# Expert pairs, reordered attention, a folded MLP, and a time mix whose exponents come from one difference

**Trace summary.** One profiled execution on the slowest core, in us unless ns is written; L12 is line 12 of the kernel. 1 busy time (PEld: TensorE's weight loads), 2 busy tenths in 40 slices (PEclk: granted clock), 3 DMA queues, 4 the chain that ended last, 5 costly groups with the idle time before them and its releaser, 6 DMA issues. The chain is left out here.

```text
span 7250.4 us, 179381 instructions
## 1 busy us (share of the span) xinstructions
PE 6187.3 (85%) x63491; PEld 3811.4 (53%) x63491; DVE 4766.1 (66%) x9521; ACT 3330.0 (46%) x6232; POOL 3049.3 (42%) x3036
## 2 busy tenths in 40 slices
PE   7799999998879888889887666669999999999998
PEld 2366666665446666666544222235555555555555
DVE  2476666676446666666645799966666666666666
ACT  4444444445764444444477566633333333333333
POOL 6433333331003333333300687755555555555555
PEclk7799999999989999999999888879999999999999
DMA  3100000000000000000000000000000000000000
GB/s 38 24 1 1 1 1 1 1 1 2 0 9 1 2 1 1 1 1 1 2 0 0 2 1 1 1 11 8 8 8 6 8 8 8 8 6 8 8 8 9
DMA packets 19752, 37.73 MB, mean 5 GB/s; under 512 B 6114, under 2 KB 11074, under 8 KB 18976
## 3 DMA queue, kind: packets, MB, share of 16 engines
q0 software_dynamic: 6336, 5.69, 1.1%
q1 hardware_dynamic: 12768, 22.48, 1.0%
HBM read 14.99 MB, written 13.16 MB: 4 GB/s over the span
## 5 line engine op out<-in xcount | busy, mean ns | idle before, releaser
L1695 POOL TENSOR_TENSOR moe_acc<-moe_acc,moe_scaled 128x512 f32<-128x512 f32 x816 | 1041.5, 1276 | 1111.9 <-DVE moe_scaled L1628 1080.1
L504 POOL TENSOR_TENSOR scores<-scores,rmax 128x392 f32<-128x392 f32 x768 | 648.9, 845 | 1905.4 <-DVE rmax L771 1905.4
L663 ACT ACTIVATE pt<-pt_ps 98x512 f32<-98x512 f32 x1024 | 613.0, 599 | 1485.0 <-PE pt_ps L581 1479.7
L1518 ACT ACTIVATE moe_hidden<-moe_phid,moe_b 128x512 f32<-128x512 f32 x816 | 561.5, 688 | 1349.6 <-PE moe_phid L1418 1341.0
L1429 PEld LDWEIGHTS moe_pout<-moe_w,moe_hidden 128*64 128x64 f32 x26112 | 847.9, 140 | 527.7 <-issue 292.2
L1418 PE MATMUL moe_phid<-moe_h,moe_w 64*128 64x512 f32 x3264 | 954.8, 662 | 98.6 <-issue 97.8
L1429 PE MATMUL moe_pout<-moe_w,moe_hidden 128*64 128x64 f32 x26112 | 967.3, 228 | 28.1 <-DVE moe_hidden L1622 23.6
L1628 DVE TENSOR_TENSOR moe_scaled<-moe_pout,moe_wt 128x512 f32<-128x512 f32 x816 | 557.0, 683 | 432.7 <-PE moe_pout L1429 432.7
L1622 DVE TENSOR_SCALAR moe_hidden<-moe_phid,moe_b 128x512 f32<-128x512 f32 x816 | 605.6, 742 | 351.0 <-PE moe_phid L1418 350.0
L766 DVE TENSOR_TENSOR scores<-pscore,score_bias 128x392 f32<-128x392 f32 x1024 | 577.1, 564 | 295.2 <-PE pscore L566 282.6
L566 PE MATMUL pscore<-kx,qbd 64*128 64x196 f32 x4096 | 627.2, 383 | 50.7 <-issue 37.3
(11 more groups left out here) (220 smaller groups left out, 10385.7 us busy)
## 6 DMA issues: line engine op xcount, KB each, us to landing
fused_out<-moe_result SPq DMA_DIRECT2D x102, 126.0 KB
txt_rows<-in_tables,txt_ids POOLq DMA_INDIRECT x198, 3.3
patches<-in_patches SPq DMA_DIRECT2D x16, 196.0 KB, 3.3
score_bias<-in_amask SPq DMA_DIRECT2D x2, 784.0 KB
moe_w<-in_w SPq DMA_DIRECT2D x1, 1024.0 KB, 4.8
attn_w<-in_attn_w SPq DMA_DIRECT2D x2, 320.0 KB
moe_w<-in_w SPq DMA_DIRECT2D x1, 512.0 KB, 5.2
scores<-in_relbias SPq DMA_DIRECT2D x2, 196.0 KB
```

The costliest lines, as they stand in the source:

```text
L504: nc.gpsimd.tensor_tensor(scores[:, w % 4, :, :], scores[:, w % 4, :, :], rmax[:, w % 4, :].unsqueeze(2).broadcast_to([P, NH, WIN]), ALU.s ...
L663: nc.scalar.activation(pt[:, v % 2, :, :].rearrange("p g q -> p (g q)"), pt_ps[0:2 * WIN, :], ACT.Exp).then_inc(pt_out, 1)
L1518: nc.scalar.activation(hidden[:, e % 2, 0, :], phid[:, i % 3, 0:N], ACT.Relu, bias=b1[:, e:e + 1]).then_inc(hidden_act, 1)
L1695: nc.gpsimd.tensor_tensor(acc[:, buf, :, :], acc[:, buf, :, :], scaled[:, e % 2, :, :], ALU.add).then_inc(acc_out, 1)
```

**Old kernel.**

- time, median of 3 (lowest to highest): 7245.1 us (7213.42 to 7247.79)
- profiled execution: its time / its span: 7252.19 us / 7250.4 us
- TensorE busy: 6187.3 us (85%)
- VectorE busy: 4766.1 us (66%)
- ScalarE busy: 3330.0 us (46%)
- GpSimd busy: 3049.3 us (42%)
- stage borders, read from where GpSimd falls idle and the clock dips: MLPs near 1735 to 2120 and 3605 to 3990 us, time mix from there to about 4790 us, experts to the end
- 4100 to 4600 us of the time mix: one 1.30 us VectorE maximum per step: 36 steps

**Task.**

```python
# window attention and MLP of one block (windows of 49 tokens, 8 heads of 8)
h = layernorm(x, n1g, n1b); q, k, v = split(h @ qkv_w.T + qkv_b)
attn = softmax(q * scale @ k.T + relative_bias + mask)
x = x + (attn @ v) @ proj_w.T + proj_b
y = layernorm(x, n2g, n2b)
x = x + gelu(y @ w1.T + b1) @ w2.T + b2            # 64 -> 256 -> 64

# time mix, one step of the scan over the 3213 tokens (o: running maximum)
no = max(o, u + kt); a = exp(o - no); b = exp(u + kt - no)
y  = (a * p + b * vt) / (a * q + b)
no2 = max(w + o, kt); a2 = exp(w + o - no2); b2 = exp(kt - no2)
p, q, o = a2 * p + b2 * vt, a2 * q + b2, no2

# experts: 16 of them, 64 -> 128 -> 64, and a layer norm at the end
vals, idx = top_k(x @ gate_w + gate_b, 2); wgt = softmax(vals)
h = relu(einsum("bsh,ehf->bsef", x, w1) + b1)
out = einsum("bsef,efh->bseh", h, w2) + b2          # the two chosen are summed with wgt
```

**Modification.** There are four parts. Attention: the key and query projections of the next strip are issued after the weighting in slot 4 and no longer before it, and the turning of the second half, its evictions, the output projection and the second half of the values come one slot later.

```diff
-                if w == 4:
-                    pe.wait_ge(hn_out, at(n, 1, 1))
-                    nc.tensor.matmul(pb[:, 0:N], weights[:, 1, :], hn[:, :, 0, :], start=True, stop=True).then_inc(k_mm, 1)
-                    nc.tensor.matmul(pa[:, 0:N], weights[:, 0, :], hn[:, :, 0, :], start=True, stop=True).then_inc(q_mm, 1)
...
+
+            def project(n):
+
+                pe.wait_ge(hn_out, at(n, 1, 1))
+                nc.tensor.matmul(pb[:, 0:N], weights[:, 1, :], hn[:, :, 0, :], start=True, stop=True).then_inc(k_mm, 1)
+                nc.tensor.matmul(pa[:, 0:N], weights[:, 0, :], hn[:, :, 0, :], start=True, stop=True).then_inc(q_mm, 1)
...
-                    if w == 2:
+                    if w == 3:
                         pe.wait_ge(ofm_act, at(n - 1, 2, 1))
                         pe.wait_ge(ofm_dve, at(n - 1, 2, 1))
                         values(n, 1, pf)
...
-                if not first and w in (0, HALF):
+                if last is False and w == 4:
+                    project(n + 1)
+                if not first and w in (0, HALF + 1):
...
-                if w == 6 and not first:
+                if w == W - 1 and not first:
                     pe.wait_ge(ofm_act, at(n - 1, 2, 2))
...
             for w in range(W):
+                if w == 5:
+                    project(0)
                 ahead(0, w)
...
-                if not first and w in (1, HALF + 1):
...
+                if not first and w in (1, HALF + 2):
...
-                if not first and w == 6:
+                if not first and w == W - 1:
...
-                if not first and w in (1, HALF + 1):
+                if not first and w in (1, HALF + 2):
...
-                if last is not None and w in (0, 3):
-                    values(n, buf, w // 3)
+                if last is not None and w in (0, 4):
+                    values(n, buf, w // 4)
```

```diff
+    S = 2 * K
...
+        up, upg = sb("up", [P, 4 * C]), sb("upg", [P, 4 * C])
         down = sb("down", [P, 2, C])
-        sq, logv, rstd, normed = (sb(n, [P, 2, N]) for n in ("sq", "logv", "rstd", "normed"))
-
-
-        hn = sb("hn", [P, 2, N])
-        parts = sb("parts", [P, K, 2, N], F32R)
-        upparts = sb("upparts", [P, 2, 4 * C], F32R)
+        b1 = sb("b1", [P, 2])
+        sq, logv, rstd = (sb(n, [P, 2, N]) for n in ("sq", "logv", "rstd"))
+        hn = sb("hn", [P, S, N])
...
-        pcen, pvar, pdown = ps("pcen", 4, 512), ps("pvar", 2, 512), ps("pdown", 512)
+        pcen, pvar, pdown = ps("pcen", 4, 512), ps("pvar", 2, 512), ps("pdown", 2, 512)
...
+            for half in (0, 1):
+                nc.tensor.matmul(pdown[:, 0, half:half + 1], up[0:C, P * half:P * half + P],
+                                 kit.cols[0:C, CI[f"n2b{layer}"]:CI[f"n2b{layer}"] + 1], start=True, stop=True).then_inc(shift_mm, 1)
+            pe.wait_ge(upg_out, 1)
+            pe.wait_ge(b1_out, 2)
...
-            def go_up(p, s):
-                pe.wait_ge(hi_out, at(p, 2 * K, 2 * s + 2))
-                pe.wait_ge(lo_out, at(p, 2 * K, 2 * s + 2))
+            def go_up(t, s):
                 for half in (0, 1):
+                    pe.wait_ge(gelu_out, at(t, 4 * S, 4 * (s - 1) + 2 * half + 2))
                     for b in (0, 1):
-                        i = 2 * half + b
-                        pe.wait_ge(gelu_out, at(p, 4 * K, 4 * (s - 1) + i + 1))
-                        cols = slice(P * half, P * half + P)
-
-                        nc.tensor.matmul(pup[:, i, 0:N], upparts[:, 0, cols], parts[:, s, b, :],
-                                         start=True, stop=False)
-                        nc.tensor.matmul(pup[:, i, 0:N], upparts[:, 1, cols], parts[:, s, b, :],
-                                         start=False, stop=True).then_inc(up_mm, 1)
-
-            def go_down(p, c):
-                pe.wait_ge(stream_out, at(p, K, c))
+                        rows = slice(C * b, C * b + C)
+                        nc.tensor.matmul(pup[:, 2 * half + b, 0:N], upg[rows, P * half:P * half + P], hn[rows, s, :],
+                                         start=True, stop=True).then_inc(up_mm, 1)
+
+            def go_down(t, c):
+                pe.wait_ge(stream_out, at(t, S, c - 1))
                 for half in (0, 1):
-                    pe.wait_ge(gelu_out, at(p, 4 * K, 4 * c + 2 * half + 2))
+                    pe.wait_ge(gelu_out, at(t, 4 * S, 4 * c + 2 * half + 2))
                     for b in (0, 1):
-                        done = nc.tensor.matmul(pdown[C * b:C * b + C, 0:N], down[:, half, :], gel[:, c % 2, 2 * half + b, :],
-                                                start=(half == 0), stop=(half == 1))
+                        done = nc.tensor.matmul(pdown[C * b:C * b + C, c % 2, 0:N], down[:, half, :],
+                                                gel[:, c % 2, 2 * half + b, :], start=(half == 0), stop=(half == 1))
...
-            with act.Fori(0, PAIRS) as p:
+            open_all(act, sq_out, logv_out, rstd_out, gelu_out)
+            with act.Fori(0, PAIRS // 2) as t:
...
-                    c = s - 3
-                    if 0 <= c < K:
-                        act.wait_ge(normed_out, at(p, K, c + 1))
-                        act.wait_ge(lo_out, at(p, 2 * K, 2 * c - 2))
-                        nc.scalar.activation(hn[:, c % 2, :], normed[:, c % 2, :], ACT.Identity,
-                                             bias=kit.col(f"n2b{layer}"), scale=kit.col(f"n2g{layer}")).then_inc(hn_out, 1)
-                for c in range(K):
-                    act.wait_ge(down_mm, at(p, K, c - 1))
...
                         nc.scalar.activation(gel[:, c % 2, i, :], pup[:, i, 0:N], ACT.Gelu,
-                                             bias=kit.col(f"b1{('lo', 'hi')[i // 2]}{layer}")).then_inc(gelu_out, 1)
+                                             bias=b1[:, i // 2:i // 2 + 1]).then_inc(gelu_out, 1)
...
-            nc.vector.tensor_copy(upparts[:, 0, :], up[:, :]).then_inc(uphi_out, 1)
-            dve.wait_ge(uphi_out, 1)
-            nc.vector.tensor_tensor(upparts[:, 1, :], up[:, :], upparts[:, 0, :].bitcast(F32),
-                                    ALU.subtract).then_inc(uplo_out, 1)
...
-                        nc.vector.tensor_tensor(normed[:, c % 2, :], pcen[:, c % 4, 0:N], rstd[:, c % 2, :],
-                                                ALU.mult).then_inc(normed_out, 1)
-                    c = s - 1
-                    if 0 <= c:
-                        dve.wait_ge(hn_out, at(p, K, c + 1))
-                        if c == 0:
-                            dve.wait_ge(up_mm, at(p, 4 * K, 0))
-                        for b in (0, 1):
-                            half = slice(C * b, C * b + C)
-                            nc.vector.tensor_copy(parts[half, c, b, :], hn[half, c % 2, :]).then_inc(hi_out, 1)
-                        dve.wait_ge(hi_out, at(p, 2 * K, 2 * c + 2))
-                        for b in (0, 1):
-                            half, other = slice(C * b, C * b + C), slice(C - C * b, P - C * b)
-                            nc.vector.tensor_tensor(parts[other, c, b, :], hn[half, c % 2, :],
-                                                    parts[half, c, b, :].bitcast(F32), ALU.subtract).then_inc(lo_out, 1)
-                for c in range(K):
-                    x = kit.stream[:, bass.ds(p, 1), c * N:(c + 1) * N].rearrange("p a n -> p (a n)")
-                    dve.wait_ge(down_mm, at(p, K, c + 1))
-                    nc.vector.scalar_tensor_tensor(out=x, in0=pdown[:, 0:N], scalar=kit.col(f"b2{layer}"), in1=x,
+            nc.vector.tensor_scalar(upg[:, :], up[:, :], kit.col(f"n2g{layer}"), None, ALU.mult).then_inc(upg_out, 1)
+            dve.wait_ge(shift_mm, 2)
+            for half, name in ((0, "b1lo"), (1, "b1hi")):
+                nc.vector.tensor_tensor(b1[:, half:half + 1], pdown[:, 0, half:half + 1], kit.col(f"{name}{layer}"),
+                                        ALU.add).then_inc(b1_out, 1)
+            with dve.Fori(0, PAIRS // 2) as t:
+                for c in range(S):
+                    dve.wait_ge(rstd_out, at(t, S, c + 1))
+                    if c == 0:
+                        dve.wait_ge(up_mm, at(t, 4 * S, 0))
+                    nc.vector.tensor_tensor(hn[:, c, :], pcen[:, c % 4, 0:N], rstd[:, c % 2, :], ALU.mult).then_inc(hn_out, 1)
+                for c in range(S):
+                    x = strip(t, c)
+                    dve.wait_ge(down_mm, at(t, S, c + 1))
+                    nc.vector.scalar_tensor_tensor(out=x, in0=pdown[:, c % 2, 0:N], scalar=kit.col(f"b2{layer}"), in1=x,
```

```diff
-                nc.scalar.activation(e[:, 0, :], e[:, 0, :], ACT.Exp, bias=decay).then_inc(a2_out, 1)
+                nc.scalar.activation(e[:, 0, :], e[:, 0, :], ACT.Exp, scale=-1.0).then_inc(a2_out, 1)
                 ready(e2_out, c)
...
                 ready(d1_out, c)
-                nc.scalar.activation(e[:, 2, :], e[:, 2, :], ACT.Exp).then_inc(a1_out, 1)
```

(186 more changed lines are left out.)

72 lines of the change are left out of this document (31 added, 41 removed).

**Estimate beforehand.** Stages bound separately: experts and mostly attention by TensorE, time mix by VectorE, the changed MLP by ScalarE's gelus. 260 + 150 + 100 + 40 = 550 us off 7,245 gives 6,695 us, range 6,500 to 6,880 eight times in ten.

**After the run.** Change in run time: -4.0%.

The changed kernel took 6947.86 us (median of 3, 6947.77 to 6948.29) against 7245.1 us: a ratio of 0.9603, 95% interval 0.9562 to 0.9643. The profiled execution has a span of 6946.0 us against 7250.4 us, 304.4 us less.

A forecast was written before the change was run, and what follows sets the result against it.

The forecast's parts named there:

- pairing two experts, with a later gate, saves 260 us: Experts, bound by TensorE: fewer array layout changes, less waiting of the gate and a cheaper sum start together save 260 us.
- 163 us for fewer changes of array layout: Experts: pairing drops two up/down layout changes per pair, 8 pairs, 51 chunks, 0.4 us, 163 us.
- most of the 54.7 us that TensorE waited for the gate's input: Experts: gate and its input stand in neighbouring pairs, so most of the 54.7 us waiting for VectorE goes.
- some 50 us for the start of the next sum: Experts: start_sum changes array layout less often, saving some 50 us.
- The prediction's own way to the other side: Paired expert loop: VectorE's lumped work makes TensorE wait about 7 us per chunk beyond gains; near 7,300 us; slower: 0.04.
- 100 us were forecast for the projections' later place: Attention: later projections hide most of a 117.4 us wait, other moves hide smaller waits, some reappears: 100 us.
- The 150 us: MLP, both layers: two up matmuls become one half-array form and 111.4 us of TensorE waits mostly lose their cause: 150 us.
- ScalarE's gelus as the new limit: MLP: after the change ScalarE's four gelus bind, so 150 us is counted for both layers, not the sum.
- the forecast of 40 us: Time mix, bound by VectorE: its exchange about even, GpSimd loses one of three passes, the two disturb each other less: 40 us.

**Why the prediction was wrong.**

It forecast 6,695 us and 550 us saved; 6,947.9 us and 297 us were measured. The direction was right, the size was not. The experts alone missed their term by 285 us; the time mix missed by 40 us, and attention gave 80 us more than forecast.

**The measured gain comes from attention and MLP.** Attention lost 179.5 us and the MLPs 150.0 us by the lengths of their stages in the two traces, and nothing else gained.

**The step that failed: pairing two experts, with a later gate, saves 260 us.** The experts took 2,474.2 us after 2,449.3 us. Those 25 us are no more than a stage with the same code differed between programs here (26 us), but putting the old experts back into the changed kernel made it 41 us faster (6,906.6 us), so the saving is not there. The 260 us were 163 us for fewer changes of array layout, most of the 54.7 us that TensorE waited for the gate's input, and some 50 us for the start of the next sum, for which no row was given. All of it is time of TensorE, which was taken for the limit of the stage after the change as it had been before. That work came out as forecast: two experts took 3.93 us and no longer 4.29 us, so 0.36 us in each of 8 pairs of 51 chunks, 147 us against 163; the start of the sum took 2.18 us a chunk and no longer 3.38 us, 61 us against some 50; and TensorE's busy time in the stage fell by 205 us. But it stood still for 235 us more, and that is what went wrong. The Trainium skill says on its page "TensorEngine Tiling (Array Packing)", under Key Properties, that changing the tiling mode drains TensorE. The trace agrees, with 0.36 us for two changes less in a pair.

What it missed is the gate of the next chunk: from the gate's product on TensorE a chain of 35 small VectorE instructions leads to the gate's weights, which TensorE then turns. TensorE had ten experts of old work in between, 21.4 us, when it ran one expert at a time (gate after expert 3, turning after 13). The new order has the gate after expert 5 and the turning after 13, eight experts at 1.97 us: 15.7 us. The chain did not shrink with it. In the chunks read it took 21.0 us before, ending 2.4 us ahead of its use (5502.9 to 5523.9 us, used at 5526.3), and 23.1 us after (5518.3 to 5541.4), when TensorE had stood waiting for 2.75 us; the medians over the chunks are 21.1 and 23.1 us. So TensorE waits in each chunk, 377 us in all, for hidden tiles on both engines, for the gate's weights and for their copy, and the 205 us less of work went there. Two runs show it. With the turning and the start of the sum moved behind the two downs of their pair, the kernel took 6,812.1 us, 136 us less. With GpSimd's additions cut to 4 of 64 columns it took 6,628.1 us, 320 us less, and the chain took 18.7 us. The two were not run together, so what they give in sum is not known.

**Why the chain got longer.** With two scalings in a row, GpSimd has two additions of 1.27 us to do one behind the other, just when VectorE goes on to the gate's small operations. That the two meet there is read from the timeline; that the additions are the cause is shown by the run with short ones. Small operations that read two tiles wait: one of them went from 0.28 to 1.37 us, another from 0.16 to 0.99 us, VectorE's busy time in the stage rose by 160 us, and with the short additions they fell back to 0.34 and 0.17 us. The Trainium skill's page "SBUF — State Buffer", under Who interferes with whom, says that a VectorE instruction with two SBUF inputs contends with a GpSimd instruction that reads SBUF, and that the order of issue decides which of the two is blocked. The traces agree: the two operations were issued behind an addition and ended with it, at most 0.16 us after it, and the scaling, which reads one of its inputs from PSUM, stayed at 0.68 to 0.69 us. It is not only the two-input ones, though: the weights' denominator, a one-input operation on 8 numbers a partition, went from 0.32 to 0.99 us in the same way, and to 0.16 us with the short additions. Nor did the collisions begin with the change: the last step of the chain took 1.08 us in the old order too, and another step 1.16 us.

The prediction's own way to the other side was VectorE's work in one lump, with 7 us of waiting in each chunk beyond all gains. It had the lump and the waits, but neither the shorter room for the gate nor the collision with GpSimd, and it was priced as a remote case. TensorE's idle time came to 8.1 us a chunk (413 us) against 3.5 us before, which ate the gains and did not go beyond them. The forecast of a gain for the gate's wait came true as such (54.7 to 2.2 us), and was bought with the new one.

**Attention: the mechanism was half right, the term mis-sized.** 100 us were forecast for the projections' later place; the stage gave 179.5 us. TensorE's wait for the normalised strip went (117.4 to 3.8 us), and so did the 56.2 us that the product of the values had waited for ScalarE; together they are 170 us, and the forecast had discounted them. But the projections' later place was not needed for it: with the projections put back alone the kernel took 6,937.4 us and the wait did not return. With the second half of the values put back alone it took 6,999.1 us, with 55.0 us of waiting for ScalarE. For the wait for the strip, later values and later projections each do alone.

**MLP: the size was right, its reasons only in part.** The 150 us came out. The forecast counted on cheaper up matmuls and on TensorE's waits for the splits and the normalised strip, with ScalarE's gelus as the new limit. The splits carried it: a strip's normalising went from 2.44 us, all VectorE's, to 1.62 us, and TensorE's waits in front of the ups fell from 111.4 to 20.0 us. Up, gelu and down went only from 3.09 to 2.98 us. The forecast had read the old ups as two rows of 204.5 us and about as much again. These rows (204.5 and 189.2 us) overlap in time: together they kept TensorE busy for 239.8 us, against 214.0 us for the new ups. Nor do the gelus bind, at 2.02 us of the 2.98 us; TensorE goes on without a wait. With turns of one pair the two MLPs took 667.5 us, so 39 of the 150 us belong to the longer turn.

**Time mix: the forecast of 40 us was wrong.** The stage is as long as before, 800 us. The forecast held that VectorE bounds the stage and that a pass less on GpSimd is work less there. Read from the rows, two one-input passes of 2.09 us replace three of 1.55, 1.34 and 1.23 us, 4.18 us against 4.12 us, and VectorE's new operations take 2.58 us for 2.68 us. VectorE was busy 18 us less, and the stage did not follow; what bounds it stays open. This was read and not tested by a run.

**What to carry to other kernels.**

When work is grouped to save on the engine that bounds a stage, look for the chains on other engines that hid behind the old grouping: count the time between the place where the chain starts and the place where its result is used, in the new order, and put the place of use as late as the data allow. Two engines whose work did not meet in the old order can meet when work comes in lumps; price a small VectorE operation of the kinds that stretched here beside a busy GpSimd with the length of GpSimd's operation (1.27 us here, for 0.16 to 0.3 us of work). Before adding up the busy times of two rows of one engine, see whether they overlap in time. An operation that saves a pass is worth the pass's measured time less that of what replaces it.

**What the runs showed of the hardware that was not expected.**

- GpSimd's one-input operation with a rate from memory and a clamp took 2.09 us on 128 x 459 f32, longer than its two-input operations on the same shape (0.99 to 1.85 us in the time mix).
- A VectorE operation on 8 numbers a partition took 0.16 us beside an idle GpSimd and 0.99 us beside one that was adding 128 x 512 numbers.
- Eight f32r matmuls on 128 rows and 392 columns and four f32 matmuls on 64 rows, which run as two halves side by side (their starts are 0.007 us apart), took nearly the same time: 1.62 and 1.52 us from the first start to the down.
- With a loop body of twice the length, TensorE's waits at the turn of the loop fell from 97.8 us in 23 waits to 35.1 us in 11.
